# delta*u in two tiles, six pairs in the ring of decays, and a new order of calls

### Which function is being tuned?

```python
x = x + ln(mamba(ln(x)))
x = x + ln(ffn(ln(x)))

# mamba, with residual = its input
xz = layernorm(x, norm_w, norm_b) @ W_in          # 128 -> 2 * 256
x_ssm, z = split(xz)
x_conv = silu(causal_conv(x_ssm, taps=4) + conv_b)
dt_low, B, C = split(x_conv @ W_x, [64, 80])      # 64, 16, 16
delta = softplus(dt_low @ W_dt + b_dt)
h[t] = exp(delta[t] * A) * h[t-1] + delta[t] * u[t] * B[t]   # u = x_conv, 256 channels x 16 states
y[t] = sum_n(h[t] * C[t]) + u[t] * D
out = residual + (y * silu(z)) @ W_out

# ffn, ternary weights with a scale per output
h = silu(lin(x, w1)) * lin(x, w2)                 # 128 -> 512
h = gelu(lin(h, h1)); h = gelu(lin(h, h2))        # 512 -> 512
out = lin(h, w3)                                  # 512 -> 128
```

### What was edited?

The tile `du` gets a place for each channel chunk, so that the product for one chunk waits for the copy of two chunks back instead of the last one. The ring of decays has six places for a pair instead of seven. The lists of all five engines are reordered: in ScalarE's the logarithms of the softplus stand ahead of a decay, and the copy of the gated rows ahead of that of delta*u; in GpSimd's the norm of the next input stands ahead of the last product, and the addition that ends delta ahead of product 8; in VectorE's `deltas` and the statistics of the next input change places among the gated products; in TensorE's the turn of the gated rows comes behind the first third layer, and the product of unit 7 ahead of the last two of the first layers. The lists of head and tail change in the same sense; TensorE's and GpSimd's waits for late constants move forward in the head. The calls `second_parts`, `third_parts` and `last_parts` act for the last sequence alone.

The diff, cut to the tiles, the steps and the head where it differs:

```diff
@@ -29,7 +29,7 @@
-A_SLOTS, H_SLOTS = 7, 4
+A_SLOTS, H_SLOTS = 6, 4
@@ -126,7 +126,7 @@
-        du = sb("du", [P, SEQ])
+        du = sb("du", [P, 2, SEQ])
@@ -486,7 +479,7 @@
-                nc.scalar.activation(du_ps[:, :], du[:, :], ACT.Copy).then_inc(du_ready, 1)
+                nc.scalar.activation(du_ps[:, :], du[:, c, :], ACT.Copy).then_inc(du_ready, 1)
@@ -718,20 +712,20 @@
...
             def step(s):
                 second_gelus(s, -2, [3])
                 exp_table()
+                softplus_logs(s, 0, 1)
                 decays(s, 0, [3])
-                softplus_logs(s, 0, 1)
                 gated_rows(s, -1, 1)
+                decays(s, 0, [4])
                 normed_rows(s, 1)
-                decays(s, 0, range(4, 9))
+                decays(s, 0, range(5, 9))
                 x_conv_silu(s, 1, 0)
                 finish(s, -2)
                 x_conv_silu(s, 1, 1)
@@ -755,20 +749,20 @@
                 exp_table()
                 decays(s, 1, [2])
                 second_gelus(s, -1, [0])
+                gated_rows(s, 0, 0)
                 copy_du(s, 1, 0)
                 softplus_parts(s, 1, 1)
-                second_gelus(s, -1, [1])
-                gated_rows(s, 0, 0)
-                second_gelus(s, -1, [2])
+                second_gelus(s, -1, range(1, 3))
@@ -862,8 +855,8 @@
                 q = b * DC + c
                 pool.wait_ge(delta_ready, q + 1)
                 pool.wait_ge(xconv_ready, (b + 1) * DC)
-                wait(pool, du_ready, q)
-                nc.gpsimd.tensor_tensor(du[:, :], delta[:, c, :], x_conv[:, conv_slot(s, ahead, c), :], ALU.mult).then_inc(du_made, 1)
+                wait(pool, du_ready, q - 1)
+                nc.gpsimd.tensor_tensor(du[:, c, :], delta[:, c, :], x_conv[:, conv_slot(s, ahead, c), :], ALU.mult).then_inc(du_made, 1)
@@ -988,6 +981,7 @@
                 pre_root(s, 0)
                 both_norms(s, 0)
                 weights_lower(s, 0)
+                scale_last(s, 0)
                 add_logs(s, 0, 0)
                 delta_u(s, 0, 0)
                 pre_root(s, 1)
@@ -1062,22 +1056,21 @@
...
             def step(s):
-                products(s, -1, range(13, 16))
+                products(s, -1, range(12, 15))
                 both_norms(s, 1)
+                products(s, -1, [15])
                 products(s, 0, range(0, 2))
                 add_logs(s, 0, 1)
                 products(s, 0, range(2, 4))
@@ -1089,22 +1082,21 @@
                 root(s, -1, "x2", xf_ready)
                 delta_u(s, 0, 1)
                 x2_normed(s, -1)
-                products(s, 0, range(5, 9))
+                products(s, 0, range(5, 8))
                 add_logs(s, 1, 0)
+                products(s, 0, [8])
                 delta_u(s, 1, 0)
                 outer_norm(s, 0)
                 pre_root(s, 2)
                 products(s, 0, [9])
                 lower_first_gelus(s, -1, [0])
-                products(s, 0, [10])
-                lower_first_gelus(s, -1, [1])
-                products(s, 0, [11])
-                lower_first_gelus(s, -1, range(2, 4))
-                products(s, 0, [12])
+                products(s, 0, range(10, 12))
+                lower_first_gelus(s, -1, range(1, 4))
@@ -1297,23 +1286,23 @@
             def head(s):
                 pre_stats(s, 0)
+                deltas(s, 0, 0)
                 pre_stats(s, 1)
-                deltas(s, 0, 0)
                 weights_largest(s, 0)
                 units(s, 0, range(0, 3))
                 deltas(s, 0, 1)
                 units(s, 0, range(3, 9))
-                pre_stats(s, 2)
                 deltas(s, 1, 0)
                 gate(s, 0, 0)
+                pre_stats(s, 2)
                 units(s, 0, range(9, 16))
                 units(s, 1, range(0, 2))
                 gate(s, 0, 1)
-                weights_all(s, 0)
                 units(s, 1, [2])
                 deltas(s, 1, 1)
                 units(s, 1, [3])
                 add_residual(s, 0)
+                weights_all(s, 0)
                 o1_stats(s, 0)
                 units(s, 1, range(4, 6))
                 x2_stats(s, 0)
@@ -1387,11 +1373,10 @@
                 lower_rows(s, -1)
                 units(s, 0, [8])
                 gated_products(s, -1, [0])
+                deltas(s, 1, 0)
+                gated_products(s, -1, range(1, 3))
+                gate(s, 0, 0)
                 pre_stats(s, 2)
-                gated_products(s, -1, [1])
-                deltas(s, 1, 0)
-                gated_products(s, -1, [2])
-                gate(s, 0, 0)
                 gated_products(s, -1, [3])
                 units(s, 0, range(9, 16))
                 units(s, 1, range(0, 2))
@@ -1729,6 +1714,7 @@
                     w_gate(s, 0, range(0, 2))
                     project_x(s, 0)
                     w_delta(s, 0, 0)
+                    late_constants(s, 0)
                     w_delta(s, 0, 1)
                     turn_normed(s, 1)
                     add_skip(s, 0, 0)
@@ -1760,307 +1745,292 @@
...
                 def step(s):
+                    add_skip(s, 0, 0)
+                    units(s, 0, [0])
+                    third_parts(s, -2, [0])
                     project_out(s, -1)
+                    third_parts(s, -2, [1])
                     w_in(s, 1, 0)
                     w_in(s, 1, 1)
-                    last_parts(s, -3, [2])
                     units(s, 0, [1])
-                    third_parts(s, -2, [1])
                     w_gate(s, 1, range(0, 2))
-                    third_parts(s, -2, [2])
                     project_x(s, 1)
+                    third_parts(s, -2, range(2, 4))
                     units(s, 0, range(2, 4))
                     w_delta(s, 1, 0)
                     units(s, 0, [4])
                     turn_rows(s, -1)
-                    last_parts(s, -3, [3])
                     units(s, 0, [5])
-                    third_parts(s, -2, [3])
+                    last_parts(s, -2, range(0, 2))
                     first_layers(s, -1, [0])
                     units(s, 0, [6])
                     first_layers(s, -1, [1])
-                    last_parts(s, -2, [0])
-                    first_layers(s, -1, [2])
                     units(s, 0, [7])
+                    first_layers(s, -1, range(2, 4))
                     second_parts(s, -1, [0])
-                    first_layers(s, -1, [3])
                     add_skip(s, 0, 1)
                     units(s, 0, [8])
-                    second_layer(s, -1, range(0, 2))
+                    second_layer(s, -1, [0])
+                    last_parts(s, -2, [2])
+                    second_layer(s, -1, [1])
                     units(s, 0, [9])
                     second_layer(s, -1, range(2, 4))
                     units(s, 0, range(10, 12))
-                    gated_turn(s, 0, 0)
                     w_delta(s, 1, 1)
                     third_layer(s, -1, [0])
+                    last_parts(s, -3, [3])
                     second_parts(s, -1, [1])
-                    last_parts(s, -2, [1])
+                    gated_turn(s, 0, 0)
+                    second_parts(s, -1, [2])
                     units(s, 0, [12])
                     third_layer(s, -1, [1])
-                    second_parts(s, -1, [2])
                     units(s, 0, [13])
                     third_layer(s, -1, [2])
                     units(s, 0, [14])
                     third_layer(s, -1, [3])
+                    second_parts(s, -1, [3])
                     units(s, 0, [15])
                     last_layer(s, -1)
-                    second_parts(s, -1, [3])
-                    third_parts(s, -1, [0])
+                    turn_normed(s, 2)
                     gated_turn(s, 0, 1)
-                    turn_normed(s, 2)
-                    add_skip(s, 1, 0)
-                    units(s, 1, [0])
```

More of the change, by code:

```diff
@@ L296, in head @@
             def head(s):
+                load_x(s, 0)
                 load_split(s, 0)
-                load_x(s, 0)
                 load_x(s, 1)
                 store_rows(s, 0)
[L301 to L304, removed]
+                load_wide(s, 0, [1])
+                load_wide(s, 0, [0])
+                load_wide(s, 0, [4])
+                load_wide(s, 0, range(2, 4))
@@ L305, in head @@
                 load_wide(s, 0, [7])
-                load_wide(s, 0, [4])
-                load_wide(s, 0, [6])
                 load_x(s, 2)
+                load_wide(s, 0, range(5, 7))
+                load_residual(s, 0)
                 store_rows(s, 1)
+                load_wide(s, 1, [1])
+                load_wide(s, 1, [0])
+                load_wide(s, 1, [4])
+                load_wide(s, 1, range(2, 4))
                 weights_row(s, 0)
-                load_residual(s, 0)
-                load_wide(s, 1, [2])
@@ L327, in head @@
[L327 to L359, removed]
+                load_wide(s, 1, [7])
@@ new lines, in head @@
+                load_x(s, 3)
```

(158 more changed lines are left out.)

213 lines of the change are left out of this document (90 added, 123 removed).

### Where does the old version spend its time?

The page is one execution under the profiler, slowest core; times in us unless marked ns, Lnnn a source line. Parts: engine busy times, 40 slices in busy tenths (PEclk is TensorE's granted clock), DMA queues, the critical chain, the costliest instruction groups (busy, mean ns, idle before and its releaser), DMA issues. The chain is left out here.

```text
span 1228.8 us, 18010 instructions
## 1 busy us (share of the span) xinstructions
PE 1048.5 (85%) x5180; PEld 723.5 (59%) x5180; DVE 1088.4 (89%) x1740; ACT 945.5 (77%) x1420; POOL 1014.6 (83%) x920
## 2 busy tenths in 40 slices
PE   7557798988979898997989799898979899795947
PEld 4345575665747566574756566575746657574634
DVE  1899999999999999999999999999999999898720
ACT  4764788888878789887888888787888988784423
POOL 3687888988889898888989888898889888787622
PEclk9667999999999999999999999999999999996979
DMA  6807061441608053250806244170705326080000
GB/s 206 282 16 278 11 246 49 164 140 56 236 11 288 15 193 109 91 201 12 291 11 229 75 135 168 36 256 12 279 24 182 121 71 212 11 283 18 1 9 10
DMA packets 64516, 154.73 MB, mean 126 GB/s; under 512 B 4912, under 2 KB 30320, under 8 KB 64112
## 3 DMA queue, kind: packets, MB, share of 16 engines
q1 hardware_dynamic: 64416, 153.56, 37.0%
HBM read 148.30 MB, written 6.82 MB: 126 GB/s over the span
## 5 line engine op out<-in xcount | busy, mean ns | idle before, releaser
L845 POOL TENSOR_TENSOR state<-state,bc_wide 128x1024 f32<-128x1024 f32 x256 | 601.3, 2369 | 19.5 <-DVE state L1194 19.5
L1194 DVE TENSOR_TENSOR_SCAN state<-decay,b_in 128x512 f32<-128x512 f32 x512 | 594.2, 1202 | 0.0
L408 ACT ACTIVATE decay<-delta,a_neg 128x512 f32<-128x512 f32 x512 | 326.0, 711 | 16.5 <-DVE state L1194 8.9
L1189 DVE TENSOR_TENSOR b_in<-du_rows,bc_wide 128x512 f32<-128x512 f32 x512 | 327.3, 685 | 3.9 <-DMA bc_wide<-bc_rows 3.9
L1473 PE MATMUL y<-ident,state 128*128 128x128 f32 x2048 | 280.4, 285 | 53.4 <-POOL state L845 52.2
L1473 PEld LDWEIGHTS y<-ident,state 128*128 128x128 f32 x2048 | 244.7, 147 | 126.5 <-POOL state L845 79.1
L1491 PE MATMUL work<-hid_a,h 128*128 128x512 f32 x480 | 211.0, 592 | 0.0
L1491 PEld LDWEIGHTS work<-hid_a,h 128*128 128x128 f32 x480 | 88.9, 190 | 100.4 <-issue 100.4
L1561 PE MATMUL work<-xn_t,w_conv 128*128 128x512 f32 x256 | 114.8, 601 | 0.9 <-ACT xn_t L427 0.9
L970 POOL TENSOR_TENSOR hid_b_lo<-whole,hid_b_hi 128x512 fp32r<-128x512 f32 x64 | 81.2, 1274 | 41.1 <-ACT hid_b_hi L546 28.8
L528 ACT ACTIVATE whole<-work,s 128x512 f32<-128x512 f32 x64 | 44.0, 688 | 88.2 <-PE work L1507 87.7
(11 more groups left out here) (125 smaller groups left out, 1534.0 us busy)
## 6 DMA issues: line engine op xcount, KB each, us to landing
bc_wide<-bc_rows SPq DMA_DIRECT2D x128, 1024.0 KB, 9.4
xh<-in_x SPq DMA_DIRECT2D x16, 256.0 KB, 5.9
x_res<-in_x SPq DMA_DIRECT2D x16, 256.0 KB, 2.7
out<-out_t SPq DMA_DIRECT2D x16, 256.0 KB, 5.7
h<-in_h SPq DMA_DIRECT2D x1, 1024.0 KB, 7.0
h_r<-h_raw SPq DMA_DIRECT2D x1, 1024.0 KB, 7.9
bc_rows<-dbl SPq DMA_DIRECT2D x16, 64.0 KB, 1.6
decay<-in_conv_w SPq DMA_DIRECT2D x1, 512.0 KB, 3.4
```

The source lines that it names most:

```text
L408: nc.scalar.activation(decay[:, unit_of(b, u) % A_SLOTS, k, :], delta[:, c, :], ACT.Exp, scale=a_neg[:, c, n:n + 1]).then_inc(decay_ready, 1)
L845: nc.gpsimd.tensor_tensor(state[:, slot, :, :], state[:, slot, :, :], bc_wide[:, g, 1, :, :], ALU.mult).then_inc(prod_ready, 1)
L1189: nc.vector.tensor_tensor(b_ps[:, k, :], du_ps[:, :], bc_wide[:, g, 0, k, :], ALU.mult).then_inc(input_ready, 1)
L1194: nc.vector.tensor_tensor_scan(state[:, slot, k, :], decay[:, whole_unit % A_SLOTS, k, :], b_ps[:, k, :], 0.0, ALU.mult, ALU.add).then_inc ...
```

### How long did it take before?

| | |
|---|---|
| time, median of 3 | 1229.87 us (1229.86 to 1230.91) |
| profiled execution, its own time | 1230.76 us |
| its span | 1228.8 us |
| VectorE (DVE) busy | 1088.4 us, 89% |
| TensorE (PE) busy | 1048.5 us, 85% |
| GpSimd (POOL) busy | 1014.6 us, 83% |
| ScalarE (ACT) busy | 945.5 us, 77% |
| DMA, mean | 126 GB/s |

### Faster or slower?

The kernel now needs 0.63% more time.

| | before | after |
|---|---|---|
| median | 1229.86 us (22 runs, 1228.13 to 1231.65) | 1237.70 us (22 runs, 1229.42 to 1246.44) |
| ratio of the times | 1 | 1.0063, 95% interval 1.0048 to 1.0078 |
| profiled execution, span | 1228.8 us | 1235.7 us |
| granted clock of TensorE, mean | 0.951 | 0.940 |
| VectorE busy | 1088.4 us | 1088.3 us |

The change costs 0.63%. VectorE does the same work in the same time, and the spread of the times grew from 3.5 to 17 us, as if something happened a different number of times in each execution.

What follows compares the result with a forecast made beforehand. VectorE was taken to set the pace, busy 620.50 of 648 us. Costs of 0.15 and 0.2 to 0.4 us, less about 0.2, made about 0.2 us per batch, 3 us over 14 batches: 1233 us, range 1224 to 1241.

Steps and rivals of the forecast that it cites:

- VectorE sets the pace: In the steady stretch VectorE is busy 620.50 of 648 us, and its scans never wait for a decay.
- the ring of six pairs and the second tile of delta*u: Six pairs of decays cost nothing while decays stay ahead; the second tile removes a wait that no engine shows.
- the 69 us that the forecast reckoned with: Length of one batch in the steady stretch, some 69 us, with about 3 us of it idle on VectorE.
- Slower by 0.15 us per step: VectorE's gated products: gate plus statistics (1.9 us) overfill a gap by about 0.2 us, costing about 0.15 us per batch.
- the second gap among the gated products: Time between VectorE's second and third gated products, 1.67 us to fill, which nothing fills after the change.
- Slower by 0.2 to 0.4 us per step: Second GELUs wait for TensorE, whose four transposes take 0.55 us, partly hidden; 0.2 to 0.4 us more per batch.
- Minus 0.2 us per step: The series, moved ahead of a decay, gives back about 0.2 us per batch.
- Zero for head and tail: Head and tail do the same work in nearly the same order and are counted as zero.
- the sum of 0.2 us per batch: Net cost of about 0.2 us per batch over 14 batches, 3 us.
- its three terms: Per batch: gated products cost about 0.15 us, late second GELUs 0.2 to 0.4 us, the series gives back about 0.2 us.

### Why the range held and the reason did not

The change made the kernel slower, 1229.86 to 1237.70 us, and 1233 us with a range of 1224 to 1241 had been forecast. The main cause is one that the forecast didn't have: in the changed order the transposes of unit 7 (eight matmuls, 1.04 us together, that add up GpSimd's products) no longer stand ahead of the fourth of the feed-forward layer's first layers, TensorE works only 1.16 of 2.78 us there, and in eight of fourteen sequences its granted clock falls to half behind it. Such a fall makes the next step 1.3 to 1.9 us longer (71.7 us and more for 70.4), and in the profiled execution eight of them cost about 10 us. With those transposes alone put back in the changed kernel, it took 1226.68 us; with them alone moved in the kernel before, 1243.69 us; in the changed kernel with the gap filled by eight matmuls that compute nothing, 1231.61 us. That the time lay inside the range is luck: neither the loss of some 10 us nor the gain of 3.1 us at the start, which made up for part of it, was in the forecast.

Point by point:

- VectorE sets the pace, and the ring of six pairs and the second tile of delta*u cost and give nothing in the steps: consistent with the trace. No scan waited for a decay, and undisturbed steps take 70.4 us before and after (not the 69 us that the forecast reckoned with). Neither was tested alone.
- Slower by 0.15 us per step, because the second gap among the gated products is empty and the third overfilled: the second gap is empty as described (1.67 us idle), but gate and statistics just fill the third: they took 1.76 us (855.06 to 856.82), not 1.9. From the first to the last product it is 7.33 us for 7.26, and the whole step is no longer.
- Slower by 0.2 to 0.4 us per step, because the turn of the gated rows comes behind the first third layer and makes the second GELUs late, and with them the statistics of x2: this did not happen. The GELUs still follow each other after 2.9 to 3.0 us, and the wait of 0.17 us ahead of those statistics is gone.
- Minus 0.2 us per step for the softplus series that stands ahead of a decay: it gave back nothing. VectorE's wait for ScalarE at the end of the series went from 3.2 us over the whole kernel to 0.5, but the wait of the same instruction for VectorE's own instruction before it went from 4.9 to 7.5, so 8.1 us became 8.0.
- Zero for head and tail: wrong. The tail is 1.7 us longer, by late falls (139.5 us with the transposes of unit 7 put back, 140.0 before the change), and the third sequence starts 3.1 us earlier in the profiled execution. The parts of these 3.1 us: 0.8 us up to the first scan, 1.3 us in the first sequence and 1.0 us in the second; which of the reordered calls gives it was not tested, and VectorE's wait for the first loads of B and C, 3.9 us before and 2.5 us after, is only part of it.

The step that failed is thus the sum of 0.2 us per batch: its three terms come to nothing in undisturbed steps. In its place stand a gain of 3 us at the start and a loss of some 10 us through the clock. The gaps between the first layers were priced for VectorE alone, whose idle time they are, but the change also emptied TensorE's gap ahead of the fourth. The row read for the steady stretch had a granted clock of 0.99, not 1.00: a fall now and then was to be seen before the change.

Why the clock falls there stays open. The quiet stretch is not enough: in the other six of the fourteen sequences it was the same, with no fall behind it, and the kernel before has one (1.17 us of work in 2.78 us) ahead of the third first layer, with no late fall. The falls come in series: six sequences in a row in the changed kernel, 71.7 us apart in the steps of that length (285.2, 356.9, 428.6 us), and twelve in a row where the transposes were moved alone. What starts and ends a series is not shown. The spread of the times, 1229.42 to 1246.44 us, fits a number of long steps that differs between executions, but only the profiled ones show their steps, so this is argued.

The page "TensorE: Matmul & The Clock Gate" of the Trainium skill says, in "HAM oscillation — how this bites in real kernels", that a loop in which TensorE waits for a DMA in every iteration starts each next one at the slow clock and pays for it every time. This trace agrees in part: the late falls come again and again, with 71.7 us for a step behind one and 70.4 us without, but in eight of fourteen sequences with the same gap. The section tells it of long idle gaps; here the longest idle stretch in the gap was 1.25 us, and the measurement decides.

### What carries over to other kernels?

Before moving short work on TensorE out of a gap, look at what is left in that gap, not only at who waits for the work: eight transposes of 1.04 us were worth 11 us of the kernel as filling. Such a gap can't be priced by its length, as the one 2.4 us earlier in the kernel before brought no late fall; a run tells. When an order of calls is changed, compare single steps and the granted clock in each, since a mean over the steady stretch (0.99 and 0.98 here) hides two kinds of steps. And a time that spreads over 1.4% where the kernel before spread over 0.3% can be a sign of something that comes and goes, here in some steps and not in others, to be looked for in the trace before any engine's order is priced.

### What did the runs show of the hardware?

TensorE's clock fell though no idle stretch in the gap was longer than 1.25 us; what had gone before was 1.16 us of work in 2.78 us. The same figures stand in six sequences of the changed kernel, and 1.17 of 2.78 us ahead of the third first layer of the kernel before, with no fall behind them, so they alone don't tell when the clock falls.

VectorE's instruction for the softplus series (sp_abs and sp_u) got stuck behind GpSimd. It reads two operands in SBUF, and takes as little as 0.67 us. In the kernel before with VectorE's new order among the gated products alone, 13 of its 32 calls took 3.17 to 3.28 us, and each ended 0.54 or 0.55 us after a product of GpSimd. One of them took 3.17 us and ended at 436.15 + 3.17 = 439.32 us, the product at 431.75 + 7.03 = 438.78 us:

```profile
436.15 3.17 DVE L1250 SCALAR_TENSOR_TENSOR sp_abs<-sp_abs,sp_u 128x512 f32<-128x512 f32 x1
```

```profile
431.75 7.03 POOL L845 TENSOR_TENSOR state<-state,bc_wide 128x1024 f32<-128x1024 f32 x3
```

In the changed kernel, where the product that would collide stands behind the series, it took 0.94 us and ended 0.54 us after the last product as well (850.15 + 0.94 = 851.09; 845.86 + 4.69 = 850.55). The scans and the multiplications from PSUM beside the same products kept their 1.2 and 0.69 us. The page "SBUF — State Buffer" of the Trainium skill says, in "Who interferes with whom", that a VectorE instruction with two inputs in SBUF contends with a GpSimd instruction that reads SBUF; the 3.17 us agree. By the same lines the scan, with one of its inputs in PSUM, should be free of it, and it was.
